# Four blocks over 16 sequences: one-instruction copies of transposed exponentials, landmark lanes five rounds apart, negative causal scores, clip and factor of the norms on ScalarE

## What was changed

The change has four parts. The two transposed banks of a pair of heads are copied by one ScalarE instruction instead of one on ScalarE and one on VectorE. The causal block's scores, bias and mask are formed with the opposite sign, VectorE takes a minimum, and ScalarE's exponential has the scale -1, so the separate negation is gone and each head's exponentials wait for that head alone. The lower bound on the squared norms of the local block is made by a Relu on ScalarE with a bias of -1e-24, which the logarithm adds back, and the factor 8 of the queries is a bias of log 8 in the exponential. The landmark lanes start five rounds apart, and lane n idles n rounds between its landmark and its sequence program.

```diff
@@ -104,6 +104,7 @@
         ident = sb(top, "ident", [P, P])
         ones = sb(top, "ones", [P, P])
         eps = sb(top, "eps", [P, 1])
+        least = sb(top, "least", [P, 3])
         pick = sb(top, "pick", [P, 8])
         a_of = b_of = {lane: list(range(lane, n_seq, LANES)) for lane in range(LANES)}
         x_buf = [sb(top, f"x{n}", [P, TPS, P]) for n in range(LANES)]
@@ -205,6 +206,8 @@
             return norm_dve, 1
 
         dve.memset(ones[:, :], 1.0)
+        for column, value in enumerate((1e-24, -1e-24, math.log(8.0))):
+            dve.memset(least[:, column:column + 1], value)
         for n in range(LANES):
             dve.memset(c_values[n][:, :, :, HD_A:HD_A + 1], 1.0)
             dve.memset(values[n][:, :, :, HD_B:HD_B + 1], 1.0)
@@ -806,11 +809,13 @@
             else:
                 act.activation(dst[:, :], bank[:, 0:SEQ], ACT.Copy).then_inc(*did("act.feat"))
 
-        def dve_peaks(lane, h, spans, bias, ex, sm):
+        def dve_peaks(lane, h, spans, bias, ex, out, op):
+
             did, at = seq.of(lane)
             for i, (lo, hi) in enumerate(spans):
                 mark = dve.tensor_tensor_reduce(out=ex[:, lo:hi], in0=psum[:, 2 * lane + h, lo:hi], in1=bias[:, lo:hi], scale=1.0,
-                                                scalar=LOWEST, op0=ALU.add, op1=ALU.max, accum_out=sm[:, 2 * h + i:2 * h + i + 1])
+                                                scalar=LOWEST if op == ALU.max else -LOWEST, op0=ALU.add, op1=op,
+                                                accum_out=out[:, 2 * h + i:2 * h + i + 1])
             mark.then_inc(*did(f"dve.peak{h}"))
 
 
@@ -888,8 +893,7 @@
                     mm.then_inc(*did(f"pe.turned{h}"))
                 yield
 
-                pe.wait_ge(*at("act.et0"))
-                pe.wait_ge(*at("dve.et1"))
+                pe.wait_ge(*at("act.et"))
                 for h in range(2):
                     for i in range(TPS):
                         out = b0[:, 65 * (2 * h + i):65 * (2 * h + i) + 65]
@@ -931,12 +935,14 @@
                     act.wait_ge(*at(f"act.{name}{i}"))
                     act.activation(squares[:, i, :], rows[:, i, :], ACT.Square).then_inc(*did(f"act.{name}_squared{i}"))
 
-            def norm(out, name):
-
-                act.wait_ge(*at("dve.clipped"))
-                act.activation(sm[:, 128:144], sm[:, 16:32], ACT.Ln).then_inc(*did("act.log"))
+            def norm(out, name, log_of_factor):
+
+                act.wait_ge(*at(f"dve.{name}_ss"))
+                act.activation(sm[:, 112:128], sm[:, 16:32], ACT.Relu, bias=least[:, 1:2]).then_inc(*did("act.clipped"))
+                act.wait_ge(*at("act.clipped"))
+                act.activation(sm[:, 128:144], sm[:, 112:128], ACT.Ln, bias=least[:, 0:1]).then_inc(*did("act.log"))
                 act.wait_ge(*at("act.log"))
-                act.activation(out, sm[:, 128:144], ACT.Exp, scale=-0.5).then_inc(*did(f"act.{name}_norm"))
+                act.activation(out, sm[:, 128:144], ACT.Exp, scale=-0.5, bias=log_of_factor).then_inc(*did(f"act.{name}_norm"))
 
             def turned(out, name):
                 act.wait_ge(*at(f"pe.{name}_turned0"))
@@ -948,14 +954,14 @@
             yield
             copied(x_k, "k")
             yield
-            norm(sm[:, 96:112], "q")
+            norm(sm[:, 48:64], "q", least[:, 2:3])
             squared(x_k, "k")
             yield
             act.wait_ge(*at("pe.v0"))
             act.activation(values[lane][:, 0, :, 0:HD_B], psum[:, 2 * lane, :].rearrange("p (h d) -> p h d", d=HD_B),
                            ACT.Copy).then_inc(*did("act.v"))
             yield
-            norm(sm[:, 32:48], "k")
+            norm(sm[:, 32:48], "k", 0.0)
             turned(q_turn, "q")
             yield
             yield
@@ -971,8 +977,8 @@
                                               scale=eights[:, i:i + 1])
                     mark.then_inc(*did(f"act.exped{h}"))
                 yield
-                act.wait_ge(*at("pe.turned0"))
-                act.activation(et[:, 0, :], psum[:, 2 * lane, 0:KEYS], ACT.Copy).then_inc(*did("act.et0"))
+                act.wait_ge(*at("pe.turned1"))
+                act.activation(et, both(lane)[:, :, 0:KEYS], ACT.Copy).then_inc(*did("act.et"))
                 yield
                 yield
             act.wait_ge(*at("pe.turned0"))
@@ -992,9 +998,7 @@
                     dve.wait_ge(*at(f"act.{name}_squared{i}"))
                     mark = dve.tensor_reduce(out=sm[:, 16 + HEADS_B * i:16 + HEADS_B * (i + 1)], axis=AX.X, op=ALU.add,
                                              in_=squares[:, i, :].rearrange("p (h d) -> p h d", d=HD_B))
-                mark.then_inc(*did("dve.ss"))
-                dve.wait_ge(*at("dve.ss"))
-                dve.tensor_scalar(sm[:, 16:32], sm[:, 16:32], 1e-24, None, ALU.max).then_inc(*did("dve.clipped"))
+                mark.then_inc(*did(f"dve.{name}_ss"))
 
             def turned(out, name):
                 dve.wait_ge(*at(f"pe.{name}_turned1"))
@@ -1008,28 +1012,24 @@
             dve.wait_ge(*at("pe.v1"))
             dve.tensor_copy(values[lane][:, 1, :, 0:HD_B], b1.rearrange("p (h d) -> p h d", d=HD_B)).then_inc(*did("dve.v"))
             dve.wait_ge(*at("act.q_norm"))
-            dve.tensor_scalar(sm[:, 112:128], sm[:, 96:112], -8.0, None, ALU.mult)
-            dve.tensor_scalar(sm[:, 48:64], sm[:, 96:112], 8.0, None, ALU.mult).then_inc(*did("dve.q_scaled"))
             summed("k")
             yield
             turned(q_turn, "q")
             yield
             yield
             turned(k_turn, "k")
-            dve.wait_ge(*at("dve.q_scaled"))
             yield
             for c in range(HEADS_B // 2):
                 for h in range(2):
                     dve.wait_ge(*at(f"pe.scored{h}"))
-                    dve_peaks(lane, h, SPANS_B, band, ex[:, h, :], sm)
-                minus = sm[:, 112:128].rearrange("p (i h) -> p h i", i=TPS)[:, 2 * c:2 * c + 2, :]
+                    dve_peaks(lane, h, SPANS_B, band, ex[:, h, :], sm, ALU.max)
+                eights = sm[:, 48:64].rearrange("p (i h) -> p h i", i=TPS)[:, 2 * c:2 * c + 2, :]
                 pair = lambda lo: sm[:, lo:lo + 4].rearrange("p (h i) -> p h i", h=2)
                 dve.wait_ge(*at("dve.peak1"))
-                dve.tensor_tensor(pair(4), pair(0), minus, ALU.mult).then_inc(*did("dve.negated"))
-                yield
-                yield
-                dve.wait_ge(*at("pe.turned1"))
-                dve.tensor_copy(et[:, 1, :], b1[:, 0:KEYS]).then_inc(*did("dve.et1"))
+                dve.scalar_tensor_tensor(out=pair(4), in0=pair(0), scalar=-1.0, in1=eights, op0=ALU.mult,
+                                         op1=ALU.mult).then_inc(*did("dve.negated"))
+                yield
+                yield
                 yield
                 dve.wait_ge(*at("pe.o"))
                 o = b0[:, 0:260].rearrange("p (h i e) -> p h i e", h=2, i=2)
@@ -1272,21 +1270,21 @@
             yield
             act.wait_ge(*at("pe.qk"))
             act.activation(k_t, b1[:, SEQ:2 * SEQ], ACT.Copy).then_inc(*did("act.k"))
-            act.activation(q_t, b1[:, 0:SEQ], ACT.Copy, scale=1.0 / math.sqrt(P)).then_inc(*did("act.q"))
+            act.activation(q_t, b1[:, 0:SEQ], ACT.Copy, scale=-1.0 / math.sqrt(P)).then_inc(*did("act.q"))
             yield
             yield
             for g in range(QUADS):
                 for c in range(2):
                     yield
-                    act.wait_ge(*at("dve.negated"))
                     for h in range(2):
+                        act.wait_ge(*at(f"dve.peak{h}"))
                         for i, (lo, hi) in enumerate(SPANS_C):
                             mark = act.activation(ex[:, h, lo:hi], ex[:, h, lo:hi], ACT.Exp, bias=sm[:, 4 + 2 * h + i:5 + 2 * h + i],
-                                                  scale=1.0)
+                                                  scale=-1.0)
                         mark.then_inc(*did(f"act.exped{h}"))
                     yield
-                    act.wait_ge(*at("pe.turned0"))
-                    act.activation(exp_t[:, c, 0, :], b0[:, 0:KEYS], ACT.Copy).then_inc(*did("act.et0"))
+                    act.wait_ge(*at("pe.turned1"))
+                    act.activation(exp_t[:, c, :, :], both(lane)[:, :, 0:KEYS], ACT.Copy).then_inc(*did("act.et"))
                     yield
                 act.wait_ge(*at("pe.pv"))
                 act.activation(rows, b0[:, 0:SEQ], ACT.Copy).then_inc(*did("act.rows"))
@@ -1310,13 +1308,9 @@
                 for c in range(2):
                     for h in range(2):
                         dve.wait_ge(*at(f"pe.scored{h}"))
-                        dve_peaks(lane, h, SPANS_C, c_bias[:, head_of(g, 2 * h + c), :], ex[:, h, :], sm)
-                    dve.wait_ge(*at("dve.peak1"))
-                    dve.tensor_scalar(sm[:, 4:8], sm[:, 0:4], -1.0, None, ALU.mult).then_inc(*did("dve.negated"))
-                    yield
-                    yield
```

(24 more changed lines are left out.)

## The computation

```python
def nystrom(x):                                  # 16 heads of 8, 128 landmarks
    Q, K, V = heads(x @ Wq.T + bq), heads(x @ Wk.T + bk), heads(x @ Wv.T + bv)
    Q, K = Q * s, K * s                          # s = 1 / sqrt(sqrt(8))
    Q_lm, K_lm = mean_of_pairs(Q), mean_of_pairs(K)
    k1, k2, k3 = softmax(Q @ K_lm.T), softmax(Q_lm @ K_lm.T), softmax(Q_lm @ K.T)
    return (k1 @ iterative_inv(k2)) @ (k3 @ V)   # 6 iterations V = 0.25 V (13 I - KV (15 I - KV (7 I - KV)))

def local(x):                                    # 2 layers, 8 heads of 64, window 64
    q, k, v = split(shift_token(x) @ wqkv)
    q = q / clip(norm(q), 1e-12) * q_scale       # per head
    k = k / clip(norm(k), 1e-12) * k_scale
    q, k = rotary_xpos(q, k)
    sim = (8.0 * q) @ k.T                        # masked outside the window of 64
    x = x + softmax(sim) @ v @ wo
    a, g = split((layernorm(shift_token(x)) * ln_g + ln_b) @ w1 + b1)
    return x + (a * gelu(g)) @ w2 + b2

def causal(x):                                   # 16 heads of 8
    k, q, v = split(x @ W_kqv)
    score = q @ k.T / sqrt(128) + m * (key - query)
    return softmax(where(key <= query, score, -inf)) @ v

def experts(x):                                  # 8 experts of rank 64, the best 2
    gates = softmax of the two largest of x @ Wg.T + bg
    return sum of gates * 2 * (gelu(x @ W1[e].T) @ W2[e].T) over the two

for block in (nystrom, local, causal, experts):
    x = x + layernorm(block(layernorm(x)))
```

## The kernel as it stood

| | before |
|---|---|
| median of 3 runs | 3228.56 us (3217.59 to 3237.88) |
| time of the profiled execution | 3220.5 us |
| span in its profile | 3219.2 us, 58905 instructions |
| TensorE busy | 2781.9 us, 86% |
| VectorE busy | 2155.1 us, 67% |
| ScalarE busy | 1854.9 us, 58% |
| GpSimd busy | 1266.5 us, 39% |
| granted TensorE clock, mean | 0.927 |

### Its profile

One profiled execution on the slowest core, in us unless ns is written; L12 is line 12 of the kernel. 1 busy time (PEld: TensorE's weight loads), 2 busy tenths in 40 slices (PEclk: granted clock), 3 DMA queues, 4 the chain that ended last, 5 costly groups with the idle time before them and its releaser, 6 DMA issues.

```text
span 3219.2 us, 58905 instructions
## 1 busy us (share of the span) xinstructions
PE 2781.9 (86%) x21827; PEld 2206.4 (69%) x21827; DVE 2155.1 (67%) x6794; ACT 1854.9 (58%) x4758; POOL 1266.5 (39%) x1316
## 2 busy tenths in 40 slices
PE   4769999999999999999789876998869987699986
PEld 2348888888888888888577654776547675476754
DVE  4336666666666666666777678676687767876675
ACT  4644444454445454444567665776656766567664
POOL 2433443344334433344845107461055810458100
PEclk9869999999999999999899888998879999799997
DMA  4220000000000000000000000000000000000000
GB/s 152 103 86 11 15 18 14 11 14 14 14 14 14 15 14 11 14 8 1 1 1 1 1 5 11 1 1 1 1 11 4 1 1 1 11 4 1 1 1 7
DMA packets 40926, 49.40 MB, mean 15 GB/s; under 512 B 4416, under 2 KB 35264, under 8 KB 40640
## 3 DMA queue, kind: packets, MB, share of 16 engines
q1 hardware_dynamic: 40640, 45.64, 4.3%
HBM read 26.75 MB, written 18.87 MB: 14 GB/s over the span
## 4 chain that ended last, share of the span: by engine, by line
PE 61%; DVE 21%; ACT 5%; POOL 5%; issue 2%; POOLq 0%; DVEq 0%
PE psum L482 9%; PE psum L487 8%; PE psum L841 5%; DVE work L812 4%; PE psum L1240 3%; POOL work L704 3%; PE psum L1129 3%; PE psum L878 2%; PE psum L896 2%; PE psum L445 2%; PE psum L911 2%; PE psum L474 2%; DVE work L635 2%; PE psum L887 2%; PE psum L453 2%
## 5 line engine op out<-in xcount | busy, mean ns | idle before, releaser
L704 POOL TENSOR_TENSOR work<-work 128x544 f32<-128x544 f32 (+1 forms) x384 | 442.7, 1164 | 794.9 <-DVE work L635 794.9
L482 PE MATMUL psum<-work 128*128 128x136 f32 x3072 | 413.6, 286 | 0.2 <-DVE work L641 0.2
L487 PE MATMUL psum<-work 128*128 128x136 f32 x3072 | 406.1, 283 | 4.2 <-DVE work L635 4.2
L482 PEld LDWEIGHTS psum<-work 128*128 128x128 f32 x3072 | 380.9, 194 | 30.0 <-issue 29.3
L487 PEld LDWEIGHTS psum<-work 128*128 128x128 f32 x3072 | 374.6, 191 | 38.1 <-issue 28.5
L574 ACT ACTIVATE work<-work 128x544 f32<-128x544 f32 (+1 forms) x320 | 181.7, 579 | 348.0 <-DVE work L641 346.4
L635 DVE SCALAR_TENSOR_TENSOR work<-work,psum 128x544 f32<-128x544 f32 x384 | 275.2, 720 | 112.3 <-PE psum L482 108.2
L641 DVE SCALAR_TENSOR_TENSOR work<-psum,work 128x544 f32<-128x544 f32 x320 | 230.0, 722 | 112.9 <-PE psum L487 70.3
L841 PE MATMUL psum<-b_wqkv,feat 128*128 128x512 f32 x384 | 211.4, 678 | 40.2 <-ACT work L927 36.0
L970 ACT ACTIVATE work<-work,small 128x128 f32<-128x128 f32 (+1 forms) x512 | 223.6, 512 | 33.9 <-DVE small L1028 33.0
L812 DVE CUSTOM_DVE_ANT_0 work<-psum,c_bias 128x128 f32<-128x128 f32 (+1 forms) x512 | 152.4, 354 | 94.1 <-PE psum L1240 93.1
(11 more groups left out here) (233 smaller groups left out, 6385.6 us busy)
## 6 DMA issues: line engine op xcount, KB each, us to landing
kern<-k_turn SPq DMA_DIRECT2D x32, 512.0 KB, 2.6
k_turn<-kern SPq DMA_DIRECT2D x64, 256.0 KB, 2.9
stream<-in_x SPq DMA_DIRECT2D x4, 512.0 KB, 6.2
x<-in_x SPq DMA_DIRECT2D x16, 128.0 KB, 2.4
out<-stream SPq DMA_DIRECT2D x16, 128.0 KB, 1.9
b_wqkv<-in_b_wqkv SPq DMA_DIRECT2D x2, 768.0 KB, 4.7
f_w<-in_f_w SPq DMA_DIRECT2D x2, 341.0 KB, 5.5
b_rope<-in_b_rope SPq DMA_DIRECT2D x2, 256.0 KB, 4.1
```

The costliest lines, as they stand in the source:

```text
L482: mm = pe.matmul(out_of(j), st[:, j, 0:P], st[:, j, :], start=True, stop=True)
L487: mm = pe.matmul(out_of(j), diff[:, j, 0:P], diff[:, j, :], start=True, stop=True)
L704: pool.tensor_tensor(lin[:, :, columns], part[:, :, columns], diff[:, :, columns], ALU.subtract).then_inc(*did("pool.lin"))
```

## A guess before measuring

No engine was taken as full in the sequences; waits crossing engines in fixed order left TensorE some 270 us idle. From 3228 us, minus 71 (VectorE), minus 5 (early start), plus 32 (ScalarE), landmark zero: 3184 us, range 3130 to 3228.

## On the chip

Faster: a run takes 3.7% less time than it did.

The changed kernel took 3108.32 us, the median of six runs (3098.02 to 3116.81), against 3225.41 us for the kernel before in six runs. The ratio is 0.9633 with a 95% interval of 0.9606 to 0.9661: 117 us or 3.7% faster. The forecast was 3184 us with a range down to 3130 us, so the direction was right and the size was far too small.

A forecast was written before the change was run, and what follows sets the result against it.

The forecast's parts named there:

- The landmark term: Landmark stretch: lanes five rounds apart keep the number of rounds, TensorE being 96% busy; zero, give or take 12 us.
- The price of VectorE's time: Whole kernel: the chain carries 676 of VectorE's 2155 busy us, 31%, so about 230 us removed count as 71 us.
- The clip and factor term: Sequence programs: 64 clips (44 us) and 64 factor multiplications (22 us) leave VectorE; small clips add 13 us on ScalarE.
- The negation term: Causal block: 128 negations (22 us) leave VectorE, and the first head's exponentials start earlier, 5 us more.
- The copy term: Sequence programs: 256 copies (141 us) leave VectorE; longer ScalarE copies add 83 us, a third counted as exposed.
- The forecast's case for a slower kernel: PV products wait for later copies, 67 us, and uneven landmark rounds cost 10 us: about 3270 us; slower by over 1%, 0.10.

## Looking back

### Why the prediction had the direction and missed the size

The main cause of the 117 us is the part that was put at zero. **The landmark lanes five rounds apart alone made the kernel 56 us faster** (3167.85 us, ratio 0.983), and with them GpSimd's subtraction in the iterations nearly left the chain that ended last (82 us of it before, 16 us after, in the 1100 us from 300 us on). The clip and factor on ScalarE are worth 31 us in the changed kernel and the negative scores 19 us, each measured by taking it out alone; some 11 us are left that no single part accounts for. The single copy, by the time that it takes off VectorE the largest term of the forecast, gave nothing in the changed kernel. The distance was not taken out of the changed kernel, but there lane 0 leaves the landmark block 48.5 us earlier, and with the distance alone 46.7 us.

**The landmark term: 0, give or take 12 us, was forecast, 56 us were measured.** The step that failed is the argument that TensorE was 96% busy there and so had nothing to give. The same stretch, 300 to 1400 us, before and after:

```profile
300.00:1400.00 1100.00, 1053.47 (x9577) 930.06 (x9576) 722.12 (x1339) 541.84 (x1329) 433.52 (x431) 0.99 0.05 14
```

```profile
300.00:1400.00 1100.00, 1059.03 (x9969) 950.63 (x9968) 737.03 (x1392) 558.75 (x1380) 452.02 (x448) 1.00 0.04 14
```

The busy time grew by 0.5% and the matmuls by 4.1%. The records of matmuls overlap (one of L482 lasts 286 ns on the page before, and TensorE did one matmul every 115 ns in this stretch), so short waits do not show as idle time. The Trainium skill, "Perfetto Trace Analysis", section "Identifying the Most-Contended Engine", calls matmul busy time a poor measure of how near TensorE is to its limit; these two rows agree. The chain had said it already: in that stretch GpSimd's subtraction of the iteration stood with 7.5%, 82 us, although GpSimd was busy only 39% of the time. Two lanes an even number of rounds apart do the same half of an iteration in the same round, and GpSimd gets two subtractions of 1.34 us at once. Five rounds apart one lane's product stands beside the other's square: the subtractions that follow another one at once fell from 81 of 322 to 21 of 335, and the subtraction's part of the chain from 82 to 16 us. With the lanes four rounds apart it stayed on the chain (6.3%), and lane 0 left the block 12 us earlier instead of 47. With the lanes six rounds apart and most subtractions cut from 1.34 to 0.25 us it left 30 us earlier. So the distance is shown to be the cause of the 56 us, and GpSimd's service to be a part of it. How large a part is open: the cut left 5.2% of the chain on the subtraction, and it also shortens each lane's own steps. Two lanes' updates following each other on VectorE, or the mix of the other phases, were not separated, and no other odd distance was tried.

**The price of VectorE's time.** The forecast took some 230 us off VectorE and counted 31% of it, 71 us, VectorE's chain time over its busy time in the whole kernel. All these instructions lie in the sequences. From 1574.9 to 2827.7 us, where all lanes are in their sequences, the pieces on VectorE of the chain that ended last sum to 397 us before, and VectorE is busy 913 us there: 44%. At that share the same 230 us would have counted for 100 us, and the sum would have been 3155 us; this is an estimate from these two numbers.

**The clip and factor term: some 66 us of VectorE time at 31%, 20 us, less 4 us on ScalarE, were forecast; 47 us alone and 31 us in the changed kernel were measured.** The clip's own time was read rightly; the factor multiplications took 0.45 us on average, not half a clip's 0.69. The place was not priced. From 1620 us on ScalarE had waited 44.9 us for the clip at the head of its queue, and with the clip moved it waited 10.8 us for the sum. The instructions stand in a fixed order on each engine, so while ScalarE waits there the other lanes' instructions behind wait too. An average share of the chain does not see such a place. On ScalarE the clip takes a steady 0.30 us; on VectorE it took 0.17 us without a GpSimd instruction beside it and 0.85 us on average with one.

**The negation term: 12 us were forecast (7 of VectorE time, 5 for the early start); 27 us alone and 19 us in the changed kernel were measured.** The direction was right and the term was mis-sized. Which half of it was too small, the price of VectorE's time or the early start of each head's exponentials, the runs do not separate.

**The copy term: 44 us off VectorE less 28 us of exposed ScalarE time, 16 us net, were forecast; 33 us alone and nothing in the changed kernel were measured.** Without the single copy the changed kernel took 3098.25 us, ratio 0.961 against 0.963 with it. The step that failed is a fixed charge for ScalarE, whatever the other parts do. In the stretch in which all lanes are in their sequences the copy alone added 103 us to the chain's time on ScalarE and took 92 us from VectorE's; beside the other parts it added 136 us and took 109 us. Which of the other three parts makes the difference was not tried.

**The sum.** The forecast priced four parts separately and added them, 44 us in all. Of the 73 us that it missed, 56 are the landmark term. The other three parts were forecast at 44 us and brought 61 (117 less 56), so their sum came out nearer than their terms, one too high and two too low: that is luck. Alone the three took 33, 27 and 47 us off, 107 in sum, of which 61 were left together; so they overlap. All three relieve VectorE, whose share of the chain fell from 21% to 11%, while ScalarE's rose from 5% to 14%; that this is the reason is argued, not shown. The forecast's case for a slower kernel was also added up wrongly (3228 us, 67 us for products that wait and 10 us in the landmark block make 3305 us, not 3270); it did not come in.

The stretch in which all lanes are in their sequences, the same 7250 matmuls in both kernels, became 53 us shorter, and part of this shows on TensorE: its busy time fell from 1042.5 to 1019.4 us, 23 us, and the granted clock rose from 0.89 to 0.92. With the distance alone, which leaves the sequences as they were, both stayed (1041.8 us and 0.89). That fewer waits brought the faster clock, and that the clock brought time, is not shown: over 21 further runs of the kernel before the mean granted clock lay between 0.914 and 0.940 and the time between 3216 and 3232 us, and the one did not follow the other.

### What to carry to other kernels

When lanes run through the same alternating steps, try distances at which different steps meet in a round, and look for an engine that is mostly idle but stands on the chain: two lanes may be asking for it at once. A high busy share of TensorE is no proof that it can't go faster; count matmuls per microsecond. Price an instruction by the chain of the stage where it stands and by the wait that ends with it, not by its time and a mean share of the whole kernel. When several parts relieve the same engine, time the finished kernel without each of them in turn: one may be worth nothing.

### What the runs showed of the hardware that was not expected

A VectorE instruction on 16 columns in SBUF (a `tensor_scalar`) took 0.17 us alone and 1.09 and 1.31 us beside GpSimd instructions with two SBUF inputs, and ended within 0.1 us of them. Of the 64 clips of the kernel before, the 14 with no GpSimd instruction beside them took 0.17 to 0.18 us, the other 50 took 0.85 us on average and 1.32 us at most. A reduction of 512 columns from SBUF on the same engine did not stretch: 105 of its 128 executions before ran beside a GpSimd instruction, and none took over 0.68 us. In the changed kernel it is the same; here are its 84 executions between 1600 and 2700 us (durations shortest/median/longest in ns):

```profile
L999 DVE TENSOR_REDUCE small<-k_turn x84: 668/672/680, 1599.8 to 2685.0; 128x8 f32<-128x512 f32 x84
```

The Trainium skill, "SBUF — State Buffer", section "Who interferes with whom", says that a `tensor_scalar` in a two-port mode and a GpSimd instruction exclude each other for a whole instruction, and that `tensor_reduce` is free of this on this chip. The durations agree on both; in which mode the 16 columns ran, no trace shows. With the clip moved to ScalarE, the Relu on the same 16 columns took between 0.29 and 0.31 us in all 56 cases from 1620 us on.
